# A graph network on one core: SyncE fetches one gather tile in 64 row by row in the attention passes

**Profile.** The page is one execution under the profiler, slowest core; times in us unless marked ns, Lnnn a source line. Parts: engine busy times, 40 slices in busy tenths (PEclk is TensorE's granted clock), DMA queues, the critical chain, the costliest instruction groups (busy, mean ns, idle before and its releaser), DMA issues. The chain is left out here.

```text
span 5402.3 us, 52668 instructions
## 1 busy us (share of the span) xinstructions
PE 3032.8 (56%) x15318; PEld 2729.4 (51%) x15318; DVE 2585.2 (48%) x5263; ACT 1434.4 (27%) x3810; POOL 3194.1 (59%) x3360
## 2 busy tenths in 40 slices
PE   2566667667377777777754233323322566666665
PEld 2465566566366666666622233222322556655665
DVE  2345444455377777777773111111212355455555
ACT  0001010011388888888652000000000011111111
POOL 4666666663566666666114666666664666666662
PEclk7566656656688988888876566666665555566556
DMA  4333333332333333333023111111112333333331
GB/s 116 83 96 99 100 99 98 100 100 67 97 101 102 102 102 102 102 102 102 15 120 117 45 49 50 49 50 51 50 49 64 82 98 98 100 96 94 102 94 53
DMA packets 249589, 458.49 MB, mean 85 GB/s; under 512 B 105256, under 2 KB 147498, under 8 KB 249290
## 3 DMA queue, kind: packets, MB, share of 16 engines
q0 software_dynamic: 119808, 280.51, 20.2%
q1 hardware_dynamic: 129482, 174.48, 9.9%
HBM read 411.70 MB, written 43.03 MB: 84 GB/s over the span
## 5 line engine op out<-in xcount | busy, mean ns | idle before, releaser
L881 POOL DMA_INDIRECT rows<-gat_table,src_i x1664 | 1576.0, 947 | 853.0 <-issue 478.8
L1569 POOL DMA_INDIRECT rows<-mlp_table,src_i x832 | 788.7, 948 | 507.3 <-issue 304.2
L1299 POOL DMA_INDIRECT rows<-rel_table,rel_i x832 | 786.9, 946 | 443.8 <-issue 298.5
L1168 PE MATMUL p_sum<-rows,hot 128*128 128x133 f32 x3328 | 779.9, 422 | 37.2 <-issue 23.2
L1160 PEld LDWEIGHTS p_adc<-adw,hot_t 128*128 128x128 f32 x3328 | 656.7, 302 | 273.3 <-DVE hot_t L919 204.2
L1160 PE MATMUL p_adc<-adw,hot_t 128*128 128x8 f32 x3328 | 654.7, 334 | 231.2 <-DVE hot_t L919 173.0
L1168 PEld LDWEIGHTS p_sum<-rows,hot 128*128 128x128 f32 x3328 | 728.8, 323 | 39.2 <-issue 22.0
L1458 PE MATMUL p_sum<-hot,rows 128*128 128x128 f32 x1664 | 307.7, 351 | 703.7 <-DVE hot L1326 375.9
L1730 PE MATMUL p_sum<-hot,rows 128*128 128x128 f32 x3328 | 515.2, 327 | 333.8 <-issue 298.2
L1730 PEld LDWEIGHTS p_sum<-hot,rows 128*128 128x128 f32 x3328 | 495.3, 240 | 375.4 <-issue 334.8
L1458 PEld LDWEIGHTS p_sum<-hot,rows 128*128 128x128 f32 x1664 | 286.0, 262 | 723.0 <-DVE hot L1326 386.9
(11 more groups left out here) (259 smaller groups left out, 3878.5 us busy)
## 6 DMA issues: line engine op xcount, KB each, us to landing
drow<-in_dst_rows SPq DMA_DIRECT2D x208, 512.0 KB
rows<-gat_table,src_i POOLq DMA_INDIRECT x1664
rel_table<-tab SPq DMA_DIRECT2D x49, 512.0 KB, 2.6
rows<-mlp_table,src_i POOLq DMA_INDIRECT x832
eat<-in_edge_t SPq DMA_DIRECT2D x104, 128.0 KB
rows<-rel_table,rel_i POOLq DMA_INDIRECT x832
mlp_table<-tab SPq DMA_DIRECT2D x11, 512.0 KB
gat_table<-tab SPq DMA_DIRECT2D x7, 479.5 KB, 4.8
```

What stands on the lines that cost most here:

```text
L881: pool.indirect_dma_start(out=rows[:, n % RING, t, :], out_offset=None, in_=net.gat_table[:, :], in_offset=bass.IndirectOffsetOnAxis(ap=ne ...
L1168: end = nc.tensor.matmul(p_sum[:, 0:SUMS], hot[:, n % HALF, t, :], rows[:, n % RING, t, 0:SUMS], start=(t == 0), stop=(t == T - 1))
L1299: pool.indirect_dma_start(out=rows[:, n % RING, t, :], out_offset=None, in_=net.rel_table[:, :], in_offset=bass.IndirectOffsetOnAxis(ap=ne ...
L1569: pool.indirect_dma_start(out=rows[:, n % RING, t, :], out_offset=None, in_=net.mlp_table[:, :], in_offset=bass.IndirectOffsetOnAxis(ap=ne ...
```

**Starting point.**

| what | us |
|---|---|
| median of 3 runs | 5410.2 (5404.36 to 5412.29) |
| the profiled execution | 5404.03 |
| its span | 5402.3 |
| GpSimd busy in the span | 3194.1 (59%) |
| of that, the gathers of the two attention passes (1664) | 1576.0 |
| TensorE matmuls busy in the span | 3032.8 (56%) |
| VectorE busy in the span | 2585.2 (48%) |

**Task.**

```python
def gat(h, a_src, a_dst, src, dst):          # h: nodes x 4 heads x 32
    logits = leaky_relu(a_src[src] + a_dst[dst], 0.2)
    e = exp(logits - segment_max(logits, dst)[dst])
    alpha = e / (segment_sum(e, dst)[dst] + 1e-16)
    return segment_sum(h[src] * alpha[:, :, None], dst)
```

**Modification.** In both attention passes the last tile (tile 7) of every eighth group (n % 8 == 7) is no longer gathered by GpSimd. SyncE loads that tile's 128 source indices into one partition, reads 32 at a time into its registers, and issues one transfer per row, 128 per such group, from the table's address given by a register. The transfers are spread over SyncE's steps: 32 two steps ahead, 32 one step ahead, 64 in the group's own step. VectorE waits for them before it reads the group. There are 13 such groups in each pass. GpSimd issues 819 gathers per pass where there were 832. The fetched bytes are the same.

```diff
+ROW_EVERY = 8
+AT_ONCE = 32
+def by_rows(n):
+    return n % ROW_EVERY == ROW_EVERY - 1
+def row_chunks(sh, step):
+    return [(step + ahead, q) for q, ahead in enumerate((2, 1, 0, 0)) if step + ahead < sh.NG and by_rows(step + ahead)]
+def wait_rows(eng, s, n):
+    eng.wait_ge(s.gathered[n % RING], (n // RING + 1) * 16 * (T - 1) if by_rows(n) else (n // RING + 1) * 16 * T)
+    if by_rows(n):
+        visit = n // ROW_EVERY
+        eng.wait_ge([s.by_row0, s.by_row1][visit % 2], (visit // 2 + 1) * 16 * P)
+def load_row_index(sp, a, s, idx_row, visit):
+    tile = (visit * ROW_EVERY + ROW_EVERY - 1) * T + T - 1
+    sp.dma_start(idx_row[0:1, visit % 2, :], a["src_rows"][tile:tile + 1, :]).then_inc([s.row_index0, s.row_index1][visit % 2], 16)
+def fetch_rows(nc, sp, sh, a, s, idx_row, rows, table, step):
+    for n, q in row_chunks(sh, step):
+        visit = n // ROW_EVERY
+        if q == 0:
+            wait(sp, s.summed, n - RING + 1)
+            if n + ROW_EVERY < sh.NG:
+                load_row_index(sp, a, s, idx_row, visit + 1)
+            sp.wait_ge([s.row_index0, s.row_index1][visit % 2], (visit // 2 + 1) * 16)
+        some = slice(q * AT_ONCE, (q + 1) * AT_ONCE)
+        _, at = nc.values_load_multi_w_load_instructions(idx_row[0:1, visit % 2, some], engines=[mybir.EngineType.SP], min_val=0,
+                                                         max_val=sh.NP - 1, skip_runtime_bounds_check_because="a node of the table")
+        for j, v in enumerate(at):
+            p = q * AT_ONCE + j
+            sp.dma_start(rows[p:p + 1, n % RING, T - 1, :], table[bass.ds(v, 1), :]).then_inc([s.by_row0, s.by_row1][visit % 2], 16)
...
             def fast():
-                drive(sh, [(load, 0)], pieces)
+                load_row_index(sp, a, s, idx_row, 0)
+                drive(sh, [(load, 0), (fetch, 0)], pieces)
...
             def gather(n):
                 wait(pool, s.summed, n - RING + 1)
-                for t in range(T):
+                for t in range(T - 1 if by_rows(n) else T):
...
             def logits(n):
                 dve.wait_ge(s.adc_gathered, n + 1)
-                dve.wait_ge(s.gathered[n % RING], (n // RING + 1) * 16 * T)
+                wait_rows(dve, s, n)
...
+    arrays["src_rows"] = np.ascontiguousarray(src.reshape(sh.NG * T, P))
```

More of the change, by code:

```diff
@@ L780, in gat_pass @@
     last = layer == 1
-    names = ["always", "weights_in", "w_done", "onehot", "turned_onehot", "adc_gathered", "logits", "weights_ready",
+    names = ["always", "row_index0", "row_index1", "by_row0", "by_row1", "weights_in", "w_done", "onehot", "turned_onehot", "adc_gathered", "logits", "weights_ready",
              "messages", "summed", "sums_copied", "sums_turned", "added", "index_in", "pool_passed", "sp_passed", "dve_passed", "act_passed", "pe_passed",
@@ L788, in gat_pass @@
         reld = s.sb("reld", [P, T])
+        idx_row = s.sb("idx_row", [1, 2, P], I32)
         rows = s.sb("rows", [P, RING, T, TAB])
@@ L849, in store_out, with fetch @@
                 sp.dma_start(out[:, tiles_of(unit), :], net.x[:, tiles_of(unit), :]).then_inc(stored[unit.u % 2], 16)
+            def fetch(step):
+                fetch_rows(nc, sp, sh, a, s, idx_row, rows, net.gat_table, step)
             def load_slow(g):
```

**Forecast.** The prediction took SyncE's issue of the row transfers, 95 to 114 us against 94 per eight groups, as the bound. Over by 11 us per visit after the gain, 26 visits, gives 290: 5410 + 290 = 5700 us, range 5370 to 6450.

**Effect.** The edit cost 13.3% of the run time.

The kernel with the change takes 6125.71 us (median of 8 runs, 6112.25 to 6135.49) against 5405.93 us before; the ratio is 1.1328, with a 95% interval of 1.1315 to 1.134. It is 720 us slower. The profiled execution has a span of 6123.2 us (5402.3 before).

What follows compares the result with a forecast made beforehand.

Steps and rivals of the forecast that it cites:

- SyncE's late load of the one-hot operands: Attention passes: SyncE over its share loads these operands late and everything waits, over by 11 us per visit, 26 visits, 290 us.
- the sum per visit: SyncE per eight groups: row transfers with register loads 83 to 102 us, old work 12, together 95 to 114 against 94.
- The 12: SyncE's old work per eight groups: 8 times 1.5 us, read at the pass's start, 12 us.
- The gain: GpSimd in both passes: each gather taken away may shorten a cycle by 1.25 us, 26 in all, 32 us.
- The prediction's way to the other side: SyncE's rows at 0.52 us, register loads hidden: 79 us fit under 94, giving 5378 us; chance of faster 0.28.

**Why the prediction was wrong: the right cause, two fifths of its size.**

The forecast was 5700 us, slower through SyncE, with 5370 to 6450 us as the range. The time lies within the range, but the loss is 720 us where 290 were forecast. That 6125.71 us falls into so wide a range says little for the sum.

- **Main cause: SyncE's own time.** The change gives SyncE 128 transfers per visit (eight groups), each with two register instructions, and 4 register loads. SyncE's work rises from 19.3 to 111.2 us, more than the 93.6 us that eight groups took, and eight groups now take 122.4 us. VectorE waited 716.2 us in 26 visits for rows that had not been fetched. The prediction had named one path for the delay, SyncE's late load of the one-hot operands; that path is there, with 319.9 us (2.6 before), but the rows themselves are the larger one. With one transfer in their place the kernel took 5380.06 us; with the same 128 transfers from fixed addresses, which need no registers and take SyncE 0.38 us each, 5408.23 us. So it is neither the number of small transfers nor the load on the DMA engines.
- **The step that failed: the sum per visit.** It took 105 us of SyncE's work for the length of the visit and subtracted 94. Two things were off. The work is 111.2 us: 88 us for 128 rows (0.69 us each) and 7.3 us for their register loads, together 0.74 us per row where 0.65 to 0.8 had been estimated, so this held; and 16 us for the groups' own transfers, not 12. The 12 came from the first transfers of the pass, which ran without being held up; in the kernel before they take 19.3 us per eight groups in the middle of the pass. The larger error was to leave out that an overloaded engine still waits. SyncE stood idle for 11.2 us per visit, because it may run only four groups ahead and must let VectorE, itself just released by the last row, do two more groups. This term the prediction put at nothing. 122.4 - 93.6 = 28.8 us per visit, instead of 11, times 25 visits is the 720 us.
- **The wait is a real part of the loss.** With the rows begun one step earlier and everything else kept, the wait fell from 11.2 to 5.0 us, the visit to 115.4 us and the ratio to before from 1.1328 to 1.0999, some 178 us. With the rows spread over seven steps, 32 in the first and 16 in each of the others, the wait stayed at 9.4 us and the kernel took 6171.74 us. The rows began just as early there, but the last ones came three steps after their group's own, so an early start helps only where the last rows are not put off.
- **The gain had been read about rightly.** The prediction gave each gather taken away 1.25 us, 32 us in all, since GpSimd's gathers set the pace of the passes before. With the row transfers replaced by one transfer the kernel gained 0.54% (0.33 to 0.74%), 18 to 40 us.
- **The prediction's way to the other side** supposed that rows at 0.52 us and hidden register loads fit under the visit and leave the 32 us. Rows at 0.38 us from fixed addresses did fit, and left nothing: 1.0004 of before. 64 transfers with registers, of two rows each, fit too and left little: 0.9983. Fitting was enough for no loss, not for the gain; what takes the gain back stays open.

The Trainium skill, "Perfetto Trace Analysis", section "Optimizing DMA Performance", names the issuing engine's sequencer as one of the things by which a kernel that transfers data can be bound, and asks for large descriptors there. This trace agrees on the sequencer: SyncE was at work for 111.2 of 122.4 us while the DMA engines were 28% busy. The rows are 548 bytes each; with half as many transfers of twice the size the kernel took 5398.85 us.

**What to carry to other kernels.**

Price an offload by the receiving engine's whole instruction stream per period, taken from the middle of the loop and not from its start: here 128 transfers of 0.69 us and the register loads, 95 us, to take 1.25 us from GpSimd. If the sum comes near the period, add the wait that the engine's limited lead enforces after each burst; an overloaded engine with a lead of four groups still idled for 11 of 122 us. (The depth of the ring was not changed in any run; an earlier start of the rows took 6 of the 11 us away.) An edit that keeps the transfers and takes away only what stands ahead of them (fixed addresses) tells the issuing engine's time from the load on the queues in one run.

**What the runs showed of the hardware that was not expected.**

SyncE's instructions are held up where GpSimd issues gathers. The instructions of the row fetch in the kernel after (duration in ns, min/median/max):

```profile
L140 SPq FUSED_REGOPS  x3328: 1/37/1398, 124.4 to 6086.9; - x196
L140 SPq MOVE rows<-gat_table x3328: 1/29/1398, 125.8 to 6086.9; - x196
L140 SPq DMA_DIRECT2D rows<-gat_table x3328: 1/225/1387, 126.5 to 6087.0; - x196
```

Two of these only work on registers, with medians of 37 and 29 ns, and still reach 1398 ns; about 15% of the 9984 took over 0.6 us to the next start, most of those near 0.7 or 1.4 us. Of the 3092 with no gather of GpSimd within 1.5 us, only 10 did, all in two stretches that begin 2 us after a gather and last some 6 us; of the other 6892 it was 21%. A row that overlapped a gather took 0.82 us on average and one that didn't 0.49 us. It is plainest in the pass's last row tile, when GpSimd has just issued its last gather of the pass (timeline):

```profile
1624.83 0.95 POOL L932 DMA_INDIRECT rows<-gat_table,src_i  x1 [0.30 <-issue]
```

```profile
1625.79 13.47 SPq L140 DMA_DIRECT2D rows<-gat_table  x32
...
1643.77 13.32 SPq L140 DMA_DIRECT2D rows<-gat_table  x32
```

The same 32 rows that took 25.45 and 26.38 us in the middle of the pass take 13.47 and 13.32 us, 0.42 us each. A gather alone is not enough, though: at the pass's start in the kernel before SyncE issued eight transfers between 76.98 and 81.99 us, the two of each group 0.52 to 0.57 us apart, while the first gathers ran (from 77.1 us). What holds the instructions, their supply or something that GpSimd's transfers share with SyncE, was not tried. So the offload's price depends on the engine that it relieves: where GpSimd stands still for want of rows, SyncE issues them faster.

The register loads are not cheap either. 32 values take 1.88 us in the kernel after:

```profile
L136 SPq TENSOR_LOAD <-idx_row x104: 512/1883/2164, 123.0 to 6071.7; - x104
```

The kernel with 24 values in a load needed 1.43 us and the kernels with 16 needed 0.98 us for each, by their medians: it goes by the value, some 0.06 us, and not by the load.

The Trainium skill, "Trainium Kernel Development and Optimization", section "Key Constraints", says that transfers issued by SyncE, ScalarE and GpSimd run on the same 16 DMA engines, so that issuing from several at a time saves issue time alone. By that rule this change could only trade GpSimd's issue time for SyncE's; the trace agrees, with 1.25 us of GpSimd against 95 us of SyncE per visit.

One more thing stays open. Before the change TensorE's signals for p_adc and p_sum (the targets' logit parts and the weighted sums) came late in every third group, together (282.1 and 282.3 us by the semaphore events), 3 us after GpSimd's last gather of the cycle. That GpSimd's gathers set the pace there fits the gain of the kernel with one transfer in place of the 128; what holds TensorE's signals no run shows.
